# Latent attention: the causal mask of the row maxima moved from mask matmuls into VectorE's maximum pass

## The chip, the cores and the metric

The kernel runs on one core of one Trainium2 chip. The metric is the device time of one execution in microseconds; the time before is a median over three runs. A core has five engines that run their own instruction lists and meet through semaphores: TensorE (PE in the profile, with its weight loads listed apart as PEld), VectorE (DVE), ScalarE (ACT), GpSimd (POOL) and SyncE (SP, here the issuer of most DMAs). Matmul results land in PSUM; VectorE and ScalarE can read them there.

## The reference

The program is one decoder layer on x of shape [8, 512, 256]: causal latent attention with 16 heads, then a mixed causal and cross attention, then a routed mixture of experts. The change touches the first part alone, which the reference writes as

```python
attn = jnp.einsum('bqhd,bkhd->bhqk', q_blhd, k_blhd) / jnp.sqrt(jnp.asarray(HD, dtype=x_bld.dtype))
...
mask = (jnp.arange(l)[None, :] <= jnp.arange(l)[:, None])[None, None]
...
attn = jax.nn.softmax(jnp.where(mask, attn, neg_inf), axis=-1)
y_blhd = jnp.einsum('bhqk,bkhd->bqhd', attn, v_blhd)
```

A softmax row needs its maximum over the keys that the mask lets through. Of this maximum the change speaks.

## The kernel before, in words

The stages run one after the other: preparation, projections (`latent_stage`), `latent_attention`, projections for the next attention, mixed attention, routing, experts. Between two stages all engines meet.

`latent_attention` runs 64 steps (`STEPS`): 8 sequences times 8 pairs of heads. The list of every engine is written out step by step (`steps`), with no loop at run time. One step has, on PE, for each of 4 key tiles j of 128 keys (`scores`, L753 and L754) the transposed scores of both heads of the pair, keys on the partitions and queries along the columns; query tiles ahead of the diagonal are left out, so j has 512, 384, 256 or 128 columns. L753 carries the high parts, L754 the low parts and, in one extra row, minus the maximum of every query row, so that ScalarE can apply the exponential straight from PSUM (L697). GpSimd then zeroes the upper triangle of the diagonal block (L608) and adds the probabilities over j (L619). PE multiplies probabilities and values (`values`, L764) and, with a matrix of ones, sums the rows (`sums`, L773). VectorE takes the reciprocals of the sums in four pieces (L664).

The maxima of the rows are needed before the scores, so they are made two steps ahead, by a second set of score matmuls with queries on the partitions. That is the list `MAXIMA` of six jobs, and one more, `TURN`, which transposes the finished maxima of the next step (L737) for the DMA that puts them into the extra row:

- `("both", t)`, t = 0 and 1: one query tile of both heads in one PSUM bank, two matmuls of 128 (t = 1: 256) columns (L725), then one mask matmul of 256 columns (L728);
- `("one", t, h)`, t = 2 and 3, h = 0 and 1: one matmul of 384 (512) columns (L733), then one mask matmul of 128 columns (L734).

A mask matmul multiplies the bf16 identity by `mask_n`, which is 0 up to the diagonal and -1e30 beyond it, and adds this to the diagonal block of the scores in PSUM. Then VectorE reduces the job's columns to minus their maximum: one reduction over both heads for `both` (L650), one for each `one` (L655).

The jobs alternate between two PSUM slots (`pM`). In `max_job` PE waits, before job n, until VectorE has read job n - 2 (`job_read`); in `read_max` VectorE waits until PE has made job n (`job_done`). In PE's list one job follows each head's scores (`one()`), so the jobs of a step stand in the order both 0, both 1, turn, one 2, one 2, one 3, one 3. On VectorE the last four jobs of a step are followed by one piece each of the reciprocals of the step before. So the six masks of a step stand at these places of PE's list, which the text below calls by letters:

- A: behind both 0, ahead of the scores L753 with 512 columns;
- B: behind both 1, ahead of the values L764;
- C: behind the first one 2, ahead of the values L764;
- D: behind the second one 2, ahead of L753 with 256 columns;
- E: behind the first one 3, ahead of L764;
- F: behind the second one 3, ahead of L753 with 128 columns.

62 of the 64 steps make maxima (two steps ahead); those of the first two steps are made in an opening (`OPENING`), ahead of all scores. SyncE loads queries three steps ahead and moves the turned maxima; ScalarE also copies values and stores results.

Of the kernel before, what the change touches and what calls it, by code (L numbers as in the profile page):

```python
# [5 lines left out]
F32 = mybir.dt.float32  # L6
# [4 lines left out]
ALU = mybir.AluOpType  # L11
ACT = mybir.ActivationFunctionType
AX = mybir.AxisListType
# [483 lines left out]
def latent_attention(nc, g):  # L497
# [4 lines left out]
    with ExitStack() as ctx:  # L502
# [14 lines left out]
        acc = [r.sb(f"b_acc_{k}", [P, 2, S - P], F32) for k in range(2)]  # L517
        y = [r.sb(f"b_y_{k}", [P, S], F32) for k in range(2)]
        rec = [r.sb(f"b_rec_{k}", [P, S], F32) for k in range(2)]
        pM = r.ps("b_pM", [P, 2, S])  # L520
        pS = r.ps("b_pS", [P, 2, 2, S])
        pY = r.ps("b_pY", [P, 2, S])
# [115 lines left out]
        @block.vector  # L638
        def _(dve):
            for k in range(K):  # L640
                nc.vector.memset(q2[k][LD:R, :, :].bitcast(F32), 0.0)
            for k in range(KB):
                last = nc.vector.memset(k2[k][LD:R + 1, :].bitcast(F32), 1.0)
            last.then_inc(ones_set, 1)

            def read_max(k, job, number, slot):
                dve.wait_ge(job_done, number + 1)
                if job[0] == "both":
                    w = P * (job[1] + 1)
                    nc.vector.tensor_reduce(negm[k][:, job[1]:2 * TT:TT], pM[:, slot, 0:2 * w].rearrange("p (h n) -> p h n", h=2),  # L650
                                            AX.X, ALU.max, negate=True).then_inc(job_read, 1)
                elif job[0] == "one":
                    t, h = job[1:]
                    c = h * TT + t
                    nc.vector.tensor_reduce(negm[k][:, c:c + 1], pM[:, slot, 0:P * (t + 1)], AX.X, ALU.max,  # L655
                                            negate=True).then_inc(job_read, 1)
                else:
                    nc.vector.tensor_copy(mT[k][:, :], pM[0:2 * TT, slot, 0:P]).then_inc(job_read, 1)

            def reciprocals(it, k, piece):  # L660
                if piece == 0:
                    dve.wait_ge(sums_done, it + 1)
                part = slice(piece * S // PIECES, (piece + 1) * S // PIECES)
                nc.vector.reciprocal(rec[k % 2][:, part], pY[:, 1, part]).then_inc(rec_done, 1)  # L664

            for number, (k, job) in enumerate(OPENING):
                read_max(k, job, number, number % 2)

            def body(it, k, follow):
                jobs = step_jobs(follow)  # L670
                for n in range(len(MAXIMA) + 1):
                    if n < len(jobs):
                        job = jobs[n]
                        read_max((k + 1) % K if job == TURN else (k + 2) % K, job, first_job(it) + n, (first_job(k) + n) % 2)
                    piece = n - (len(MAXIMA) + 1 - PIECES)
                    if piece >= 0 and it > 0:
                        reciprocals(it - 1, (k - 1) % K, piece)

            steps(body)
            for piece in range(PIECES):  # L680
                reciprocals(STEPS - 1, K - 1, piece)
# [28 lines left out]
        @block.tensor  # L710
        def _(pe):
            def max_job(it, k, job, number, slot):

                b = keys(it)
                if job == MAXIMA[0]:
                    pe.wait_ge(q_in[k], (it // K + 1) * 16 * LOADS)
                    if it % PAIRS == 0:
                        pe.wait_ge(keys_in[b], (it // PAIRS // KB + 1) * 16 * LOADS)
                if number >= 2:
                    pe.wait_ge(job_read, number - 1)  # L720
                if job[0] == "both":
                    t = job[1]
                    w = P * (t + 1)
                    for h in range(2):
                        nc.tensor.matmul(pM[:, slot, h * w:(h + 1) * w], q1[k][:, h, t * P:(t + 1) * P], k1[b][:, 0:w],  # L725
                                         start=h == 0, stop=False, skip_group_check=True)
                    diagonal = pM[:, slot, 0:2 * w].rearrange("p (h n) -> p h n", h=2)[:, :, P * t:w]
                    nc.tensor.matmul(diagonal, g["identb"][:, :], g["mask_n"][:, :].unsqueeze(1).broadcast_to([P, 2, P]),  # L728
                                     start=False, stop=True, skip_group_check=True).then_inc(job_done, 1)
                elif job[0] == "one":  # L730
                    t, h = job[1:]
                    w = P * (t + 1)
                    nc.tensor.matmul(pM[:, slot, 0:w], q1[k][:, h, t * P:(t + 1) * P], k1[b][:, 0:w], start=True, stop=False)  # L733
                    nc.tensor.matmul(pM[:, slot, P * t:w], g["identb"][:, :], g["mask_n"][:, :],  # L734
                                     start=False, stop=True).then_inc(job_done, 1)
                else:
                    nc.tensor.transpose(pM[0:2 * TT, slot, 0:P], negm[k][:, :], g["ident"][:, :]).then_inc(job_done, 1)  # L737

            for number, (k, job) in enumerate(OPENING):
                if job == TURN:  # L740
                    pe.wait_ge(job_read, len(MAXIMA))
                max_job(k, k, job, number, number % 2)

            def scores(it, k, j, then):

                if j == 0:
                    pe.wait_ge(ones_set, 1)
                    pe.wait_ge(row_in[k % 2], (it // 2) * 16 + 16)
                at_least(pe, exp_done, it * TT + j - 1)
                b = keys(it)  # L750
                for h in range(2):
                    out = pS[:, j % 2, h, P * j:S]
                    nc.tensor.matmul(out, k1[b][:, P * j:P * (j + 1)], q1[k][:, h, P * j:S], start=True, stop=False)  # L753
                    last = nc.tensor.matmul(out, k2[b][:, P * j:P * (j + 1)], q2[k][:, h, P * j:S], start=False, stop=True)  # L754
                    if h == 1:
                        last.then_inc(st_done, 1)
                    then()

            def values(it, k, j):
                pe.wait_ge(cut_done, it * TT + j + 1)  # L760
                if j == 0:
                    at_least(pe, y_ready, it)
                for h in range(2):
                    last = nc.tensor.matmul(pY[h * LD:(h + 1) * LD, 0, P * j:S], v[keys(it)][:, j, :], prob[k % 2][:, j, h, P * j:S],  # L764
                                            start=j == 0, stop=j == TT - 1)
                last.then_inc(pv_done, 1)

            def sums(it, k):
                pe.wait_ge(acc_done, it * ADDS + ADDS)
                at_least(pe, rec_done, PIECES * it)  # L770
                for lo, hi, src in ((0, P, prob[k % 2][:, 0, :, 0:P]), (P, S, acc[k % 2][:, :, :])):
                    for h in range(2):
                        last = nc.tensor.matmul(pY[h * LD:(h + 1) * LD, 1, lo:hi], g["ones"][:, 0:LD], src[:, h, :],  # L773
                                                start=True, stop=True)
                last.then_inc(sums_done, 1)

            def body(it, k, follow):
                jobs = step_jobs(follow)
                made = 0

                def one():

                    nonlocal made
                    if made < len(jobs):
                        job = jobs[made]
                        ahead = 1 if job == TURN else 2
                        if job == TURN and made == 0:
                            pe.wait_ge(job_read, first_job(it))
                        max_job(it + ahead, (k + ahead) % K, job, first_job(it) + made, (first_job(k) + made) % 2)
                    made += 1  # L790

                for j in range(TT):
                    scores(it, k, j, one)
                    if j >= 2:
                        values(it, k, j - 2)
                    elif it > 0:
                        values(it - 1, (k - 1) % K, j + 2)
                        if j == 1:
                            sums(it - 1, (k - 1) % K)

            steps(body)
            for j in range(TT - 2, TT):
                values(STEPS - 1, K - 1, j)
            sums(STEPS - 1, K - 1)
# [1186 lines left out]
```

## Time and profile before

| what | value |
|---|---|
| median of 3 runs | 3107.26 us (3102.22 to 3108.26) |
| the profiled execution, its own time | 3123.41 us |
| its span on the core | 3121.6 us |
| its mean granted TensorE clock | 0.937 |
| busy in the span: PE, PEld, DVE, ACT, POOL | 2810.3, 1646.6, 2129.1, 1566.5, 678.8 us |
| latent attention, first maximum matmul to last scores | 201.1 to 776.8 us |
| reductions of the maxima there (L650, L655), 64 steps | 128 and 256 instructions |
| mask matmuls there (L728, L734) | 128 and 256 instructions |

The profile is of one execution. Busy times overlap between engines, so only the engine that is never idle in a stretch sets its length. A matmul's record begins when it is at the head of the queue, and its end is modelled; the distance between the starts of two neighbours says more than a duration. The rows on which the prediction rests stand in a section of their own below.

### The profile page before, as it was taken

To read this page: it belongs to the slowest core of one execution; us is meant where nothing else is said; L and a number is where in the kernel's file an instruction comes from. 1 tells how busy PE (TensorE), PEld (TensorE's weight loads), DVE (VectorE), ACT (ScalarE), POOL (GpSimd) and SP (SyncE) were. 2 spreads that over 40 slices of the span, in tenths; PEclk is the share of its full clock that TensorE was granted. 3 is DMA by queue.
4 is the path that set the end of the run, shared out by engine and by line. 5 is a ranking of instruction groups with operands and counts; after the bars stand their busy time and mean duration, and the time that the engine had idled before them with its cause. 6 is when DMAs were issued, how large, how long until landed. Compare 5 with 4: busy or idle time off the path is not lost. (4 is left out here: it accounts for less than half of the span.)

```text
span 3121.6 us, 49673 instructions
## 1 busy us (share of the span) xinstructions
PE 2810.3 (90%) x18338; PEld 1646.6 (53%) x18338; DVE 2129.1 (68%) x4420; ACT 1566.5 (50%) x2101; POOL 678.8 (22%) x729
## 2 busy tenths in 40 slices
PE   6979999999788986999999999999999999753497
PEld 5755556555556653444444444444444444343486
DVE  5757777777354455788788878878887887266453
ACT  1423333333122220777777777777777777510232
POOL 0017777777000001000000000000000000033232
PEclk8989999999899995899999999999999999866799
DMA  5874444443689987433443343344334332221243
GB/s 199 303 223 125 123 128 127 126 122 92 212 297 305 309 268 166 90 73 72 92 84 74 79 94 75 70 91 85 71 81 95 74 71 48 78 78 42 61 123 64
DMA packets 276610, 389.28 MB, mean 125 GB/s; under 512 B 50605, under 2 KB 166667, under 8 KB 272176
## 3 DMA queue, kind: packets, MB, share of 16 engines
q1 hardware_dynamic: 258544, 358.11, 42.7%
q0 software_dynamic: 8640, 11.58, 1.8%
q10 hardware_dynamic: 9216, 16.78, 1.4%
q8 instruction: 134, 2.20, 0.3%
q14 instruction: 76, 0.62, 0.1%
HBM read 225.33 MB, written 164.86 MB: 125 GB/s over the span
## 5 line engine op out<-in xcount | busy, mean ns | idle before, releaser
L1356 ACT ACTIVATE d_prob<-d_pS 128x1024 f32<-128x1024 f32 (+4 forms) x1088 | 1002.8, 953 | 403.9 <-PE d_pS L1444 217.6
L1287 DVE TENSOR_REDUCE d_part<-d_pM 128x1 f32<-128x512 f32 x1040 | 674.2, 686 | 69.6 <-PE d_pM L1415 47.6
L1462 PE MATMUL d_pY<-d_prob,d_v 128*32 128x512 f32 (+4 forms) x4352 | 551.1, 579 | 0.6 <-ACT d_prob L1356 0.6
L1444 PE MATMUL d_pS<-d_qc,d_kc 49*128 49x512 f32 (+1 forms) x1664 | 537.8, 459 | 8.3 <-ACT d_prob L1356 8.3
L1415 PE MATMUL d_pM<-d_kc,d_qc 48*128 48x512 f32 x1288 | 524.4, 467 | 11.5 <-DMA d_kc<-c1h 4.7
L697 ACT ACTIVATE b_prob<-b_pS 128x1024 f32<-128x1024 f32 (+3 forms) x256 | 180.3, 704 | 381.6 <-PE b_pS L754 381.6
L1415 PEld LDWEIGHTS d_pM<-d_kc,d_qc 48*128 48x128 f32 x1288 | 232.6, 191 | 217.0 <-DVE d_part L1287 140.0
L664 DVE RECIPROCAL b_rec<-b_pY 128x128 f32<-128x128 f32 x256 | 241.0, 944 | 50.8 <-PE b_pY L773 50.8
L1444 PEld LDWEIGHTS d_pS<-d_qc,d_kc 49*128 49x128 f32 (+1 forms) x1664 | 247.8, 184 | 40.4 <-ACT d_prob L1356 29.4
L1256 POOL TENSOR_TENSOR d_z<-d_z,d_mean 128x256 f32<-128x256 f32 x32 | 23.5, 734 | 870.8 <-DVEq L1322 870.8
L753 PE MATMUL b_pS<-b_q,b_k 128*128 128x512 f32 (+3 forms) x512 | 206.5, 404 | 0.0
L1293 DVE CUSTOM_DVE_ANT_0 d_larger<-d_pM,d_rise 128x512 f32<-128x512 f32 x248 | 171.6, 692 | 43.5 <-DVE d_part L1287 32.5
L764 PE MATMUL b_pY<-b_prob,b_v 128*64 128x512 f32 (+3 forms) x1024 | 194.1, 458 | 0.7 <-POOL b_prob L608 0.7
L1282 DVE TENSOR_REDUCE d_negm<-d_pM 128x1 f32<-128x384 f32 (+1 forms) x256 | 153.7, 622 | 46.8 <-PE d_pM L1402 33.7
L1247 POOL TENSOR_TENSOR d_kd<-d_kc 128x1024 fp32r<-128x1024 f32 x31 | 73.6, 2375 | 508.6 <-DMA d_kc<-c1h 508.6
L753 PEld LDWEIGHTS b_pS<-b_q,b_k 128*128 128x128 f32 x512 | 99.2, 194 | 157.1 <-ACT b_prob L697 89.6
L608 POOL TENSOR_SCALAR_AFFINE_SELECT b_prob<-b_prob 128x256 f32<-128x256 f32 x256 | 104.3, 407 | 319.1 <-ACT b_prob L697 312.5
L754 PE MATMUL b_pS<-b_q,b_k 97*128 97x512 f32 (+3 forms) x512 | 166.3, 325 | 0.0
L655 DVE TENSOR_REDUCE b_negm<-b_pM 128x1 f32<-128x384 f32 (+1 forms) x256 | 148.4, 580 | 23.4 <-PE b_pM L734 23.0
L1462 PEld LDWEIGHTS d_pY<-d_prob,d_v 128*32 128x32 f32 (+1 forms) x4352 | 86.2, 108 | 139.3 <-issue 108.0
L1349 ACT ACTIVATE d_rise<-d_pM 128x512 f32<-128x512 f32 x248 | 148.4, 598 | 0.2 <-PE d_pM L1409 0.2
L619 POOL TENSOR_TENSOR b_acc<-b_acc,b_prob 128x512 f32<-128x512 f32 (+1 forms) x128 | 128.8, 1006 | 10.7
(262 smaller groups left out, 4979.4 us busy)
## 6 DMA issues: line engine op xcount, KB each, us to landing
b_q<-q0h SPq DMA_DIRECT2D x128, 256.0 KB, 3.9
d_v<-v SPq DMA_DIRECT2D x32, 1024.0 KB
d_kc<-c1h SPq DMA_DIRECT2D x128, 200.2 KB, 7.1
v<-c_vx SPq DMA_DIRECT2D x32, 768.0 KB
q0h<-a_qh SPq DMA_DIRECT2D x16, 1024.0 KB, 4.6
q0l<-a_ql SPq DMA_DIRECT2D x16, 1024.0 KB, 7.5
b_q<-q0l SPq DMA_DIRECT2D x64, 256.0 KB, 4.2
z<-b_z ACTq DMA_DIRECT2D x64, 256.0 KB, 2.0
```

The source lines that it names most:

```text
L664: nc.vector.reciprocal(rec[k % 2][:, part], pY[:, 1, part]).then_inc(rec_done, 1)
L697: nc.scalar.activation(prob[k % 2][:, j, :, P * j:S], pS[:, j % 2, :, P * j:S], ACT.Exp, scale=HD ** -0.5).then_inc(exp_done, 1)
L753: nc.tensor.matmul(out, k1[b][:, P * j:P * (j + 1)], q1[k][:, h, P * j:S], start=True, stop=False)
L754: last = nc.tensor.matmul(out, k2[b][:, P * j:P * (j + 1)], q2[k][:, h, P * j:S], start=False, stop=True)
L764: last = nc.tensor.matmul(pY[h * LD:(h + 1) * LD, 0, P * j:S], v[keys(it)][:, j, :], prob[k % 2][:, j, h, P * j:S], start=j == 0, stop=j = ...
L1282: nc.vector.tensor_reduce(negm[k][:, c:c + 1], pM[:, slot, 0:P * (t + 1)], AX.X, ALU.max, negate=True).then_inc(job_read, 1)
L1287: nc.vector.tensor_reduce(part[k][:, c, n:n + 1], pM[:, slot, :], AX.X, ALU.max, negate=True).then_inc(job_read, 1)
L1293: nc.vector.tensor_tensor_reduce(larger[:, :], pM[:, slot, :], rise[:, x % RISES, :], -1.0, FAR, ALU.add, ALU.min, part[k][:, c, 1:2]).the ...
L1356: nc.scalar.activation(prob[0:n, prob_slot(it, c), 2 * j:2 * j + 2, lo:S], pS[0:n, j, :, lo:S], ACT.Exp, scale=HW ** -0.5).then_inc(exp_do ...
L1415: nc.tensor.matmul(pM[:, slot, :], qc[k][half(a, PARTS), j, t * P:(t + 1) * P], kc[k][half(a, PARTS), j, n * S:(n + 1) * S], start=True, s ...
L1444: last = nc.tensor.matmul(pS[0:n, j, a, lo:S], keys[k][half(a, PARTS + 1), j, b * P:b * P + n], qry[k][half(a, PARTS + 1), j, lo:S], start ...
L1462: last = nc.tensor.matmul(pY[32 * h:32 * h + 32, lo:S], v[k][0:n, c, 32 * h:32 * h + 32], prob[0:n, prob_slot(it, c), h, lo:S], start=j == ...
```

## The change

The mask matmuls L728 and L734 go; the score matmuls of the maxima close their own accumulation groups. VectorE gets a tile `future` [128, 512]: zeros, and in its last 128 columns `mask_n`, filled once ahead of the steps. Each reduction becomes `masked_max`: a custom VectorE pass that adds scores (PSUM) and the last w columns of `future` (SBUF), multiplies by -1, writes the result to a tile `masked` that nobody reads, and keeps the smallest value, which is minus the maximum. An instruction that reads the accumulator out follows each pass. `both` jobs, until now one reduction over two heads, take two passes, one for each head. (In the reduction of the 384 columns of a query tile the mask lies in the last 128 of them, hence the slice `S - w:S`.) The number 3.0e38 is the start value of the minimum.

```diff
@@ -517,6 +517,9 @@
         acc = [r.sb(f"b_acc_{k}", [P, 2, S - P], F32) for k in range(2)]
         y = [r.sb(f"b_y_{k}", [P, S], F32) for k in range(2)]
         rec = [r.sb(f"b_rec_{k}", [P, S], F32) for k in range(2)]
+        FAR = 3.0e38
+        future = r.sb("b_future", [P, S], F32)
+        masked = r.sb("b_masked", [P, 2, S], F32)
         pM = r.ps("b_pM", [P, 2, S])
         pS = r.ps("b_pS", [P, 2, 2, S])
         pY = r.ps("b_pY", [P, 2, S])
@@ -642,18 +645,26 @@
             for k in range(KB):
                 last = nc.vector.memset(k2[k][LD:R + 1, :].bitcast(F32), 1.0)
             last.then_inc(ones_set, 1)
+            nc.vector.memset(future[:, 0:S - P], 0.0)
+            nc.vector.tensor_copy(future[:, S - P:S], g["mask_n"][:, :]).then_inc(ones_set, 1)
+            dve.wait_ge(ones_set, 2)
+
+            def masked_max(out, slot, lo, hi):
+
+                w = hi - lo
+                return nc.vector.tensor_tensor_reduce(masked[:, slot, lo:hi], pM[:, slot, lo:hi], future[:, S - w:S], -1.0, FAR,
+                                                      ALU.add, ALU.min, out)
 
             def read_max(k, job, number, slot):
                 dve.wait_ge(job_done, number + 1)
                 if job[0] == "both":
-                    w = P * (job[1] + 1)
-                    nc.vector.tensor_reduce(negm[k][:, job[1]:2 * TT:TT], pM[:, slot, 0:2 * w].rearrange("p (h n) -> p h n", h=2),
-                                            AX.X, ALU.max, negate=True).then_inc(job_read, 1)
+                    t, w = job[1], P * (job[1] + 1)
+                    masked_max(negm[k][:, t:t + 1], slot, 0, w)
+                    masked_max(negm[k][:, TT + t:TT + t + 1], slot, w, 2 * w).then_inc(job_read, 1)
                 elif job[0] == "one":
                     t, h = job[1:]
                     c = h * TT + t
-                    nc.vector.tensor_reduce(negm[k][:, c:c + 1], pM[:, slot, 0:P * (t + 1)], AX.X, ALU.max,
-                                            negate=True).then_inc(job_read, 1)
+                    masked_max(negm[k][:, c:c + 1], slot, 0, P * (t + 1)).then_inc(job_read, 1)
                 else:
                     nc.vector.tensor_copy(mT[k][:, :], pM[0:2 * TT, slot, 0:P]).then_inc(job_read, 1)
 
@@ -722,17 +733,13 @@
                     t = job[1]
                     w = P * (t + 1)
                     for h in range(2):
-                        nc.tensor.matmul(pM[:, slot, h * w:(h + 1) * w], q1[k][:, h, t * P:(t + 1) * P], k1[b][:, 0:w],
-                                         start=h == 0, stop=False, skip_group_check=True)
-                    diagonal = pM[:, slot, 0:2 * w].rearrange("p (h n) -> p h n", h=2)[:, :, P * t:w]
-                    nc.tensor.matmul(diagonal, g["identb"][:, :], g["mask_n"][:, :].unsqueeze(1).broadcast_to([P, 2, P]),
-                                     start=False, stop=True, skip_group_check=True).then_inc(job_done, 1)
+                        last = nc.tensor.matmul(pM[:, slot, h * w:(h + 1) * w], q1[k][:, h, t * P:(t + 1) * P], k1[b][:, 0:w],
+                                         start=True, stop=True)
+                    last.then_inc(job_done, 1)
                 elif job[0] == "one":
                     t, h = job[1:]
                     w = P * (t + 1)
-                    nc.tensor.matmul(pM[:, slot, 0:w], q1[k][:, h, t * P:(t + 1) * P], k1[b][:, 0:w], start=True, stop=False)
-                    nc.tensor.matmul(pM[:, slot, P * t:w], g["identb"][:, :], g["mask_n"][:, :],
-                                     start=False, stop=True).then_inc(job_done, 1)
+                    nc.tensor.matmul(pM[:, slot, 0:w], q1[k][:, h, t * P:(t + 1) * P], k1[b][:, 0:w], start=True, stop=True).then_inc(job_done, 1)
                 else:
                     nc.tensor.transpose(pM[0:2 * TT, slot, 0:P], negm[k][:, :], g["ident"][:, :]).then_inc(job_done, 1)
```

On PE, around places D and E (L753/L754 are the scores, L733 a maximum job, L734 its mask, L764 the values), before:

```order
L753 MATMUL b_pS<-b_q_2,b_k_0 128x256
L754 MATMUL b_pS<-b_q_2,b_k_0 128x256
L733 MATMUL b_pM<-b_k_0,b_q_0 128x384
L734 MATMUL b_pM<-mask_n,identb 128x128
L753 MATMUL b_pS<-b_q_2,b_k_0 128x256
L754 MATMUL b_pS<-b_q_2,b_k_0 128x256
L733 MATMUL b_pM<-b_k_0,b_q_0 128x512
L734 MATMUL b_pM<-mask_n,identb 128x128
L764 MATMUL b_pY<-b_prob,b_v 64x512 x2
```

and now (lines have moved: L760/L761 scores, L742 the job, L771 the values):

```order
L760 MATMUL b_pS<-b_q_2,b_k_0 128x256
L761 MATMUL b_pS<-b_q_2,b_k_0 128x256
L742 MATMUL b_pM<-b_k_0,b_q_0 128x384
L760 MATMUL b_pS<-b_q_2,b_k_0 128x256
L761 MATMUL b_pS<-b_q_2,b_k_0 128x256
L742 MATMUL b_pM<-b_k_0,b_q_0 128x512
L771 MATMUL b_pY<-b_prob,b_v 64x512 x2
```

Nothing else has moved on PE: the masks are gone and their neighbours stand side by side. On VectorE, from the first piece of the reciprocals to both 1 of the next step, before:

```order
L664 RECIPROCAL b_rec<-b_pY 128x128 [waits b_sums_done]
L655 TENSOR_REDUCE b_negm<-b_pM 128x1 [waits b_job_done]
L664 RECIPROCAL b_rec<-b_pY 128x128
L655 TENSOR_REDUCE b_negm<-b_pM 128x1 [waits b_job_done]
L664 RECIPROCAL b_rec<-b_pY 128x128
L655 TENSOR_REDUCE b_negm<-b_pM 128x1 [waits b_job_done]
L664 RECIPROCAL b_rec<-b_pY 128x128
L650 TENSOR_REDUCE b_negm<-b_pM 128x2 [waits b_job_done] x2
```

and now, from the third piece on (L675 the reciprocals; L655 is the new helper's line, `ISA` with two inputs the masked pass, `ISA` with none the accumulator's reading):

```order
L675 RECIPROCAL b_rec<-b_pY 128x128
L655 ISA b_masked,b_negm<-b_pM,b_future 128x512 [waits b_job_done]
L655 ISA b_negm 128x1
L675 RECIPROCAL b_rec<-b_pY 128x128
L655 ISA b_masked,b_negm<-b_pM,b_future 128x128 [waits b_job_done]
L655 ISA b_negm 128x1
L655 ISA b_masked,b_negm<-b_pM,b_future 128x128
L655 ISA b_negm 128x1
L655 ISA b_masked,b_negm<-b_pM,b_future 128x256 [waits b_job_done]
L655 ISA b_negm 128x1
L655 ISA b_masked,b_negm<-b_pM,b_future 128x256
L655 ISA b_negm 128x1
```

The order of jobs and reciprocals is the old one; six reductions of a step have become eight passes and eight readings of the accumulator. ScalarE, GpSimd and SyncE keep their lists.

## Rows read from the trace of the kernel before

**Rows 1.** Busy time by stretch; x counts instructions, then granted clock, DMA share, GB/s
```profile
200.00:211.00 11.00, 8.79 (x28) 5.74 (x28) 6.28 (x12) 0.00 (x0) 0.00 (x0) 0.50 0.81 172
211.00:227.00 16.00, 16.00 (x84) 10.71 (x85) 8.44 (x16) 5.63 (x8) 7.69 (x10) 0.82 0.37 95
227.00:770.00 543.00, 543.00 (x3351) 323.12 (x3347) 422.62 (x669) 201.72 (x306) 408.62 (x490) 1.00 0.44 123
```
**Rows 2.** Waits, 227 to 770 us: who waited for whom, total us, times, longest
```profile
PEld b_pS L753 <- ACT b_prob L697: 86.8, 123, 0.8
...
PEld b_pM L734 <- issue: 28.7, 181, 0.2
```
**Rows 3.** Timeline of PE, one step: start us, duration us, engine, line, operation
```profile
505.57 0.50 PE L753 MATMUL b_pS<-b_q,b_k 128*128 128x512 f32 x1
...
506.14 0.34 PE L725 MATMUL b_pM<-b_k,b_q 128*128 128x128 f32 x2
506.32 0.28 PE L728 MATMUL b_pM<-mask_n,identb 128*128 128x256 bf16 x1
...
506.67 0.40 PE L754 MATMUL b_pS<-b_q,b_k 97*128 97x512 f32 x1
...
510.78 0.34 PE L733 MATMUL b_pM<-b_k,b_q 128*128 128x384 f32 x1
510.96 0.23 PE L734 MATMUL b_pM<-mask_n,identb 128*128 128x128 bf16 x1
...
511.20 0.28 PE L754 MATMUL b_pS<-b_q,b_k 97*128 97x256 f32 x1
511.33 0.39 PE L733 MATMUL b_pM<-b_k,b_q 128*128 128x512 f32 x1
511.56 0.23 PE L734 MATMUL b_pM<-mask_n,identb 128*128 128x128 bf16 x1
511.72 1.08 PE L764 MATMUL b_pY<-b_prob,b_v 128*64 128x512 f32 x4
...
514.48 0.50 PE L753 MATMUL b_pS<-b_q,b_k 128*128 128x512 f32 x1
```
**Rows 4.** Timeline of PEld (weight loads), the same step
```profile
508.69 0.19 PEld L733 LDWEIGHTS b_pM<-b_k,b_q 128*128 128x128 f32 x1
...
510.96 0.10 PEld L734 LDWEIGHTS b_pM<-mask_n,identb 128*128 128x128 bf16 x1
510.97 0.20 PEld L753 LDWEIGHTS b_pS<-b_q,b_k 128*128 128x128 f32 x1
511.09 0.19 PEld L754 LDWEIGHTS b_pS<-b_q,b_k 97*128 97x128 f32 x1
```
**Rows 5.** Timeline of DVE, the same step
```profile
510.56 0.96 DVE L664 RECIPROCAL b_rec<-b_pY 128x128 f32<-128x128 f32 x1 [0.68 <-PE b_pY L773]
511.43 0.50 DVE L655 TENSOR_REDUCE b_negm<-b_pM 128x1 f32<-128x384 f32 x1
511.84 0.94 DVE L664 RECIPROCAL b_rec<-b_pY 128x128 f32<-128x128 f32 x1
512.70 0.63 DVE L655 TENSOR_REDUCE b_negm<-b_pM 128x1 f32<-128x512 f32 x1
513.25 0.94 DVE L664 RECIPROCAL b_rec<-b_pY 128x128 f32<-128x128 f32 x1
...
515.55 0.43 DVE L650 TENSOR_REDUCE b_negm<-b_pM 128x2 f32<-128x256 f32 x1
516.38 0.69 DVE L650 TENSOR_REDUCE b_negm<-b_pM 128x2 f32<-128x512 f32 x1 [0.40 <-PE b_pM L728]
```
**Rows 6.** Timeline of DVE in the later mixed-attention stage, at a masked pass
```profile
1517.78 0.69 DVE L1293 CUSTOM_DVE_ANT_0 d_larger<-d_pM,d_rise 128x512 f32<-128x512 f32 x1 [0.17 <-DVE d_part L1287]
1518.40 0.08 DVE L1293 DVE_READ_ACCUMULATOR2_ANT d_part<- 128x1 f32 x1
1518.40 1.28 DVE L1287 TENSOR_REDUCE d_part<-d_pM 128x1 f32<-128x512 f32 x2
```

## The prediction

> **What bounds the kernel now.** The change lies in one stage, so I read the busy times by stretch first. From 227 to 770 us PE is busy for 543.00 of 543.00 us at the full granted clock, 1.00 (2.4 GHz), VectorE for 422.62, GpSimd for 408.62, ScalarE for 201.72 [rows 1]. In the waits of this stretch no row has PE's matmuls waiting; the two rows of its weight loads stand beside a PE that is still busy with earlier matmuls [rows 2]. The timeline of one step confirms it: the first scores of two neighbouring steps start at 505.57 and 514.48 us, 8.91 us apart [rows 3]; the 543 us are 61 such steps. So a step lasts as long as PE's list, and what leaves that list is won, until another loop through VectorE becomes longer. Both are worked out below. Outside the 62 steps with maxima only the opening has masks.
>
> **What the change removes: six mask matmuls a step, 1024 columns.** A duration is no price here, since records overlap. I price each place by when the next matmul could start without the mask.
>
> - D: the job L733 (384 columns) starts at 510.78, its mask at 510.96, the second score matmul L754 behind it at 511.20 [rows 3]. The mask's weights are loaded only at 510.96, when the job has streamed; the load for L753 follows at 510.97, and the next at 511.09, so .11 to .12 of it lie bare beside a mask of only 128 columns [rows 4]. Without the mask that load fits under the job's own .18, as f32 loads behind f32 jobs do, and L753 needs only its 256 columns. A job of 512 columns takes .23 (511.33 to 511.56), one of 384 takes .18 [rows 3]: .05 for 128 columns, so L754 would start at 510.96 + .11 = 511.07. Saved: .13. F is the same with other sizes: .13.
> - E: the mask starts at 511.56, lasts .23, and the values L764 start at 511.72, .07 ahead of the mask's modelled end. Behind the job itself (511.33 + .39) that would be 511.65 [rows 3]. Saved: .07. C is the same, .07; B has 128 columns more, .12.
> - A: the mask starts at 506.32, L754 behind the next scores at 506.67 [rows 3]. The two jobs ahead have only 128 columns each, so L753's load can't hide wholly: it would start some .05 ahead of 506.32 (the second job's streaming), take .11, then 512 columns take .21: L754 at 506.59. Saved: .08.
>
> The sum is .08 + .12 + .07 + .13 + .07 + .13 = .60 us a step, PE's list then lasts 8.31. Bounds: the columns alone, 8 times .05, are .40; all loads and columns laid end to end, six times .10 more [rows 4], are 1.00. I stay with .60, since it comes from the starts of real neighbours. The rule "Back-to-back issue gap" in the Trainium skill's page "TensorE: Matmul & The Clock Gate" gives an isolated matmul columns / 2.4 GHz plus 2.5 ns: .056 for 128 columns, .109 for 256, an estimate of .44 us a step and 27 us in all, where the rows give 37; the page itself says that with weight loads in the stream the gap is longer, and rows 4 agree.
>
> **What it adds on VectorE.** The masked pass is in the trace already, in mixed attention: with 512 columns its main instruction starts at 1517.78, the reading of the accumulator at 1518.40, .62 later, and the next reduction in the same hundredth, 1518.40 [rows 6]. The reading lasts .08, but holds nobody up. A reduction of 512 columns ahead of a reciprocal occupies .55 (512.70 to 513.25), one of 384 .41 (511.43 to 511.84) [rows 5]: .14 per 128 columns. So a masked pass takes .07 more than a reduction: .62, .48, .34 and .20 for 512, 384, 256 and 128 columns. Writing the tile nobody reads is in these times.
>
> VectorE has 78% of the stretch busy [rows 1], but its work comes in one run, and two loops go through it.
>
> - Loop 1: sums on PE, reciprocal, one 2, reciprocal, one 3, reciprocal, one 3 read, then PE may make both 1. Three reciprocals of .87 (510.56 to 511.43 [rows 5]) and passes of .48, .62 and .62 with the last reading's .08 make 4.41, and waking PE .05 (below). The weights of both 1 are loaded as the scores ahead of it start, 506.67 [rows 3]; from there to the first reciprocal, 510.56, PE needs 3.89, without B and C 3.70. Together 8.16.
> - Loop 2, the longer: from the first reciprocal to both 0 are now 4.99 us (510.56 to 515.55) [rows 5]; three passes add 3 x .07, so 5.20. Both 0 is now 2 x .20 instead of .43, both 1 2 x .34 instead of .69, and .08 for the last reading: 6.36. Then PE may load the next one 2; waking it costs between 0 and .17 (the idle time ahead of the masked pass in rows 6), I take .05. From that load, 508.69 [rows 4], to the first reciprocal, 510.56, PE now needs 1.87, without mask C 1.80. Together 8.21. Before it was 4.99 + .83 + .69 + .05 + 1.87 = 8.43 against 8.91, so .48 us of slack.
>
> So the step is the longer of 8.31 (PE) and 8.21 (VectorE's loop): PE still, by .10 us. The slack shrinks from .48 to .10, and spread over the 7 passes in the loop it is .014 for each.
>
> **What else moves.** The job order is the same, and so are the waits: no new semaphore in a step. If one 2 had to wait for both 1, everything on PE behind it (values, sums) would wait too, and VectorE's reciprocal for these. ScalarE (201.72 of 543.00) and GpSimd (408.62) [rows 1] get .6 us less a step, which for GpSimd is 6.7 of 8.31: enough. The reading of `future` from SBUF costs nothing where the pass in mixed attention reads such a tile too. Filling `future` (two short instructions) lies ahead of the first job, for which VectorE waits anyway: 0, at most 1 us if bare. The opening, 200 to 211 us at the lower clock level, .50, has PE busy for 8.79 of 11 us [rows 1], PE and VectorE in turns; its 12 masks are worth between 0 and 12 x .2 = 2.4; I take 1. The other stages are untouched and start earlier by the sum.
>
> **Sum.** 62 steps x .60 = 37.2, and 1 for the opening: 38 us. The profiled execution took 3123.41 us, of which 3121.6 is the span; it lies 16 us above the median of the runs, 3107.26. Against its own time this gives 3085, against the median **3069**.
>
> **The rivals.**
>
> 1. VectorE's loop takes over, with part of the gain kept. Each of the 7 passes needs e more than rows 6 say: the step is the longer of 8.31 and 8.21 + 7e. For e = .05 it is 8.56, 22 us saved with the opening: 3085; between .03 and .07 3077 to 3094. For it: a slack of .10 is small, and a masked pass behind a reciprocal stands nowhere in this trace. Against: rows 6 show the same pass with nothing lost.
> 2. Masks are worth their columns only: .40 a step, 25 us: 3081. For it: a weight load that I take for hidden may stay bare. Against: rows 4, where it hides as soon as the neighbour is long.
> 3. Slower: the passes run end to end. If the next instruction starts only when the accumulator has been read (.08) and the pass has lost its overlap too (.69 recorded against .62 occupied, .07), e is .15 or so, and the loop 8.21 + 7 x .15 = 9.26: .35 us over 8.91, 62 x .35 = 22 us slower, 3129. It decides from e = .10, where 8.21 + .70 meets the old 8.91. The Trainium skill's page "VectorE: DVE Perf Modes", section "The DRAIN you can't avoid", speaks for it: the next operation does not start until the pipe has emptied, and operations, not semaphores, are what to save. The rows are against that: 511.43 + .50 is 511.93, and the next reciprocal starts at 511.84 [rows 5]; the reading of the accumulator overlaps wholly [rows 6].
> 4. No change that can be measured: e near .10, or PE's new short waits cost the granted clock what the masks gave back. A stretch at half clock costs half its length; nothing in 227 to 770 us shows one.
>
> That the masks stay in some form is no rival: PE's list has none of them left.
>
> **How the numbers follow.** About .2% (6 us) is what a measurement of this kernel can tell from no change. My forecast, PE still sets the step (8.25 to 8.40, 3063 to 3073 and a few us of scatter): 0.60. Rival 1: 0.19. Rival 2: 0.08. Rival 3: 0.07. Rival 4: 0.06. Faster is forecast, 1 and 2: 0.87. The low end, 3057, is .72 a step saved (part of A's and B's loads hidden too) and a few us of scatter between runs, 3102.22 to 3108.26 now. The high end, 3091, takes in rival 2 and most of rival 1; rivals 3 and 4 and the rest of 1 are left out, some 2 in 10.
>
> **What would show it.** Right: starts of first scores some 8.31 us apart; PE without idle in the steps; masked passes of .69 and readings of .08 that overlap; waits of PE for VectorE's maxima of a few us in all. Rival 1: the wait of the first one 2, or of both 1, for VectorE's passes as a row of tens of us, and VectorE without idle ahead of the reciprocals. Rival 2: no such wait, and 8.5. Rival 3: starts of the next instruction .08 or more behind the accumulator's reading. What makes the prediction wrong is above all e: it is multiplied by 7 and by 62.

## The result and the profile after

| | before | changed |
|---|---|---|
| median, runs of the same chip | 3104.74 us (3102.12 to 3108.26, 4 runs) | 3080.3 us (3073.24 to 3082.44, 4 runs) |
| profiled execution, own time | 3123.41 us | 3079.45 us |
| its span, mean granted clock | 3121.6 us, 0.937 | 3077.7 us, 0.939 |
| time between the first scores of two steps | 8.91 us | 8.36 us |

The comparison gives a ratio of 0.9892, with a 95% interval of 0.9867 to 0.9917: 26 to 41 us less. (The two medians are 24 us apart, which is just outside that interval: single runs scatter by several us.) Faster by about 1%, as forecast, and inside the range.

The busy time by stretch, in the columns of [rows 1]:

```profile
200.00:211.00 11.00, 8.12 (x18) 4.67 (x19) 7.03 (x31) 0.00 (x0) 0.00 (x0) 0.50 0.84 181
211.00:227.00 16.00, 15.99 (x84) 9.92 (x82) 10.42 (x38) 6.12 (x9) 9.71 (x13) 0.90 0.41 107
227.00:730.00 503.00, 503.00 (x2949) 295.50 (x2949) 420.91 (x1265) 198.15 (x300) 398.48 (x482) 1.00 0.48 131
```

In the steps PE is still busy without a gap, at the full granted clock. VectorE is busier than before (84% of the stretch, 78% in [rows 1]), and has twice as many instructions in a step, but PE does not wait for it. The waits of the same stretch, in the columns of [rows 2], have three rows that matter here:

```profile
PEld b_pS L760 <- ACT b_prob L708: 84.6, 120, 0.8
...
PEld b_pY L771 <- POOL b_prob L611: 15.3, 60, 0.3
...
PEld b_pM L744 <- DVE b_negm L655: 0.4, 1, 0.4
```

The first stood there before, beside a busy PE. The second is new in name only: the weight load of the values stands where the mask's load stood in [rows 2]. The third is the one wait for VectorE's maxima, 0.4 us, once in 60 steps. A wait of tens of us, the sign of rival 1, is not there.

The timeline of PE, of one step from place D to place A of the step's end:

```profile
494.49 0.50 PE L760 MATMUL b_pS<-b_q,b_k 128*128 128x512 f32 x1
...
499.48 0.34 PE L742 MATMUL b_pM<-b_k,b_q 128*128 128x384 f32 x1
499.66 0.28 PE L760 MATMUL b_pS<-b_q,b_k 128*128 128x256 f32 x1
499.77 0.29 PE L761 MATMUL b_pS<-b_q,b_k 97*128 97x256 f32 x1
499.89 0.40 PE L742 MATMUL b_pM<-b_k,b_q 128*128 128x512 f32 x1
500.22 1.08 PE L771 MATMUL b_pY<-b_prob,b_v 128*64 128x512 f32 x4
...
502.85 0.50 PE L760 MATMUL b_pS<-b_q,b_k 128*128 128x512 f32 x1
503.18 0.40 PE L761 MATMUL b_pS<-b_q,b_k 97*128 97x512 f32 x1
503.43 0.34 PE L736 MATMUL b_pM<-b_k,b_q 128*128 128x128 f32 x2
503.60 0.47 PE L760 MATMUL b_pS<-b_q,b_k 128*128 128x512 f32 x1
503.91 0.41 PE L761 MATMUL b_pS<-b_q,b_k 97*128 97x512 f32 x1
```

Read against [rows 3], from the start of the job to the start of the second matmul behind it: at D 510.78 to 511.20 was .42, and is .29 (499.48 to 499.77), .13 less, as priced. At E 511.33 to 511.72 was .39, and is .33, .06 less (.07 priced). At A 506.14 to 506.67 was .53, and is .48 (503.43 to 503.91): .05 less, where the prediction gave .08. A whole step went from 8.91 to 8.36 (494.49 to 502.85).

The timeline of VectorE in the same step:

```profile
498.01 0.56 DVE L655 CUSTOM_DVE_ANT_0 b_masked<-b_pM,b_future 128x384 f32<-128x384 f32 x1 [0.26 <-PE b_pM L742]
498.49 0.08 DVE L655 DVE_READ_ACCUMULATOR2_ANT b_negm<- 128x1 f32 x1
499.25 0.96 DVE L675 RECIPROCAL b_rec<-b_pY 128x128 f32<-128x128 f32 x1 [0.68 <-PE b_pY L780]
500.12 0.50 DVE L655 CUSTOM_DVE_ANT_0 b_masked<-b_pM,b_future 128x384 f32<-128x384 f32 x1
500.54 0.09 DVE L655 DVE_READ_ACCUMULATOR2_ANT b_negm<- 128x1 f32 x1
500.54 0.95 DVE L675 RECIPROCAL b_rec<-b_pY 128x128 f32<-128x128 f32 x1
501.41 0.63 DVE L655 CUSTOM_DVE_ANT_0 b_masked<-b_pM,b_future 128x512 f32<-128x512 f32 x1
501.97 0.08 DVE L655 DVE_READ_ACCUMULATOR2_ANT b_negm<- 128x1 f32 x1
501.97 0.95 DVE L675 RECIPROCAL b_rec<-b_pY 128x128 f32<-128x128 f32 x1
...
504.97 0.42 DVE L655 CUSTOM_DVE_ANT_0 b_masked<-b_pM,b_future 128x256 f32<-128x256 f32 x1
505.31 0.08 DVE L655 DVE_READ_ACCUMULATOR2_ANT b_negm<- 128x1 f32 x1
```

Behind a reciprocal a masked pass of 384 columns occupies VectorE for .42 (500.12 to 500.54), one of 512 for .56 (501.41 to 501.97). The reductions took .41 and .55 in the same places [rows 5]. The reading of the accumulator starts together with the next instruction. So the pass costs nothing over the reduction there. The .07 that the prediction added came from [rows 6], where the pass starts after .17 of idle time; the first pass above, after .26 idle, shows the same: .48 for 384 columns (498.01 to 498.49) against .42.

### The profile page after: what moved, and what is told of

Its sections match the earlier page's. It is cut to its first block and busy times, and to the rows that moved or that the text cites. A ratio compares the mean times of both kernels' runs of the same rounds, so it can differ in the third digit from the quotient of the medians.

```text
span 3077.7 us, 49548 instructions
## 1 busy us (share of the span) xinstructions
PE 2764.8 (90%) x17954; PEld 1617.1 (53%) x17954; DVE 2132.1 (69%) x5062; ACT 1565.5 (51%) x2101; POOL 674.4 (22%) x729
## 5 line engine op out<-in xcount | busy, mean ns | idle before, releaser
L1363 ACT ACTIVATE d_prob<-d_pS 128x1024 f32<-128x1024 f32 (+4 forms) x1088 | 1002.4, 953 | 395.9 <-PE d_pS L1451 210.0
L1451 PE MATMUL d_pS<-d_qc,d_kc 49*128 49x512 f32 (+1 forms) x1664 | 536.9, 458 | 8.3 <-ACT d_prob L1363 8.3
L675 DVE RECIPROCAL b_rec<-b_pY 128x128 f32<-128x128 f32 x256 | 243.1, 952 | 50.0 <-PE b_pY L780 50.0
L1451 PEld LDWEIGHTS d_pS<-d_qc,d_kc 49*128 49x128 f32 (+1 forms) x1664 | 247.6, 183 | 40.2 <-ACT d_prob L1363 29.4
L655 DVE CUSTOM_DVE_ANT_0 b_masked<-b_pM,b_future 128x128 f32<-128x128 f32 (+3 forms) x512 | 220.9, 460 | 23.4 <-PE b_pM L742 17.5
L760 PE MATMUL b_pS<-b_q,b_k 128*128 128x512 f32 (+3 forms) x512 | 195.2, 382 | 0.0
L771 PE MATMUL b_pY<-b_prob,b_v 128*64 128x512 f32 (+3 forms) x1024 | 194.2, 458 | 0.7 <-POOL b_prob L611 0.7
L760 PEld LDWEIGHTS b_pS<-b_q,b_k 128*128 128x128 f32 x512 | 97.3, 190 | 157.2 <-ACT b_prob L708 89.6
L761 PE MATMUL b_pS<-b_q,b_k 97*128 97x512 f32 (+3 forms) x512 | 167.7, 328 | 0.0
```

The lines of the kernel that those rows point to most:

```text
L655: return nc.vector.tensor_tensor_reduce(masked[:, slot, lo:hi], pM[:, slot, lo:hi], future[:, S - w:S], -1.0, FAR, ALU.add, ALU.min, out)
L1363: nc.scalar.activation(prob[0:n, prob_slot(it, c), 2 * j:2 * j + 2, lo:S], pS[0:n, j, :, lo:S], ACT.Exp, scale=HW ** -0.5).then_inc(exp_do ...
L1451: last = nc.tensor.matmul(pS[0:n, j, a, lo:S], keys[k][half(a, PARTS + 1), j, b * P:b * P + n], qry[k][half(a, PARTS + 1), j, lo:S], start ...
```

## The experiments

The prediction's theory: PE's list sets the step; the masks' places in that list are all that the change is worth; VectorE's new work is hidden. Against it stand the rivals that VectorE takes part in the step's length, and that the gain is not where it was put.

**The changed kernel again.** No edit; more runs.

> The changed kernel again, for a closer ratio and the granted clock of each run. The steps of latent attention are 8.36 us in its trace instead of 8.91, so 62 steps give 34 us; if the rest of the program keeps its time, the ratio is 0.989. If stretches at half clock in the later mixed-attention stage differ between the runs (two of 6.8 us in this trace, five before), the runs scatter by some 3.4 us for each of them, and the ratio lies between 0.986 and 0.993.

Measured: 3082.25 us (3073.78 to 3085.09, 6 runs) against 3111.66 us (3099.9 to 3120.44, 11 runs) of the kernel before, ratio 0.9904 (0.9883 to 0.9925), 23 to 36 us less. The step is 8.36 again.

**No masks, plain reductions.** The kernel before with the mask matmuls taken out and nothing put in their place: the maxima then run over the masked keys of the diagonal block too.

```diff
-                    nc.tensor.matmul(pM[:, slot, 0:w], q1[k][:, h, t * P:(t + 1) * P], k1[b][:, 0:w], start=True, stop=False)
-                    nc.tensor.matmul(pM[:, slot, P * t:w], g["identb"][:, :], g["mask_n"][:, :],
-                                     start=False, stop=True).then_inc(job_done, 1)
+                    nc.tensor.matmul(pM[:, slot, 0:w], q1[k][:, h, t * P:(t + 1) * P], k1[b][:, 0:w], start=True, stop=True).then_inc(job_done, 1)
...
```

> Mask matmuls of the maxima gone, VectorE's plain reductions kept: the maximum then runs over all keys of the diagonal block, the masked ones too, which a softmax forgives as long as nothing underflows. Theory (PE's own list sets the step): 8.36 us as in the changed kernel, within 0.02, and the same time in all. Rival (VectorE's longer list stretches the step or place A): 8.31 us, 3 us less in all.

Measured: 3078.51 us (3068.74 to 3082.46, 6 runs), ratio 0.9888 (0.9867 to 0.9908); step 8.36. Its busy times, and its place A:

```profile
227.00:730.00 503.00, 503.00 (x2951) 295.54 (x2949) 411.95 (x663) 198.48 (x301) 397.68 (x482) 1.00 0.48 132
```
```profile
505.09 0.34 PE L725 MATMUL b_pM<-b_k,b_q 128*128 128x128 f32 x2
505.27 0.47 PE L749 MATMUL b_pS<-b_q,b_k 128*128 128x512 f32 x1
505.57 0.41 PE L750 MATMUL b_pS<-b_q,b_k 97*128 97x512 f32 x1
```

PE's list without masks takes 8.36 with either of VectorE's lists, of 663 instructions or of 1265. And place A takes .48 (505.09 to 505.57) without any masked pass on VectorE, so the .03 missing there belong to PE's own order, not to a wait.

**Both kinds of mask.** The changed kernel with the mask matmuls put back on PE; VectorE keeps its masked passes.

```diff
-                                         start=True, stop=True)
-                    last.then_inc(job_done, 1)
+                                         start=h == 0, stop=False, skip_group_check=True)
+                    diagonal = pM[:, slot, 0:2 * w].rearrange("p (h n) -> p h n", h=2)[:, :, P * t:w]
+                    nc.tensor.matmul(diagonal, g["identb"][:, :], g["mask_n"][:, :].unsqueeze(1).broadcast_to([P, 2, P]),
...
```

> VectorE's masked passes, and PE keeps its mask matmuls (masked twice). Theory: the passes cost nothing while PE sets the step: 8.91 us as before. Rival (the passes hold up PE, and part of the gain was lost to them): more than 8.95 us.

Measured: 3104.04 us in one run, step 8.91, as in the kernel before. With masks back on PE the passes add nothing to the step.

**Only the masks of both 0 and both 1 leave PE.** Places A and B without masks, C to F with them; VectorE as in the changed kernel.

```diff
-                    nc.tensor.matmul(pM[:, slot, 0:w], q1[k][:, h, t * P:(t + 1) * P], k1[b][:, 0:w], start=True, stop=True).then_inc(job_done, 1)
+                    nc.tensor.matmul(pM[:, slot, 0:w], q1[k][:, h, t * P:(t + 1) * P], k1[b][:, 0:w], start=True, stop=False)
+                    nc.tensor.matmul(pM[:, slot, P * t:w], g["identb"][:, :], g["mask_n"][:, :],
+                                     start=False, stop=True).then_inc(job_done, 1)
```

> Masked passes on VectorE for all, but only the two masks of 256 columns (places A and B) leave PE; the four of 128 columns stay. Theory (each mask costs what its neighbours leave bare; in the two traces A gave 0.04 and B 0.12 us): 8.75 us. Rival (a mask costs its columns; here half of 1024 go): half of 0.55 us, so 8.63 us.

Measured: 3105.8 us in one run, step 8.73. Two places are worth .17 of the .55, which is what A (.05) and B (.12) give in the changed kernel's trace, and not half of it, as their columns would have it. The gain adds up place by place; a limit set by VectorE would not do that.

**A dose of extra work on VectorE.** The changed kernel with one more reciprocal, of 32 or of 128 columns, ahead of the last piece, into a tile that nobody reads.

```diff
+                if piece == PIECES - 1:
+                    nc.vector.reciprocal(spare[:, 0:128], pY[:, 1, 0:128])
```

> The changed kernel with one more reciprocal a step on VectorE, of 32 columns, ahead of the last piece; its result is not used. In the changed kernel VectorE has read the second pass of both 1 at 505.40 us and PE loads the next job's weights at 505.81: 0.41 us, less 0.05 for waking, so 0.36 us of slack in a step of 8.36. A reciprocal of 32 columns should occupy some 0.27. Theory (two limits, the longer sets the step): 8.36 us, unchanged. Rival (each microsecond of VectorE in this run of work is paid): 8.63 us.

> The same with an extra reciprocal of 128 columns, 0.87 us. Theory: VectorE's loop is then 8.36 - 0.36 + 0.87 = 8.87 us and sets the step, with PE waiting for VectorE's passes ahead of the first one 2. Rival one (all of it is paid): 9.23 us. Rival two (VectorE has room for it, the loop does not exist): 8.36 us.

Measured: with 32 columns 3075.8 us in one run and a step of 8.36, unchanged; with 128 columns 3096.64 us in one run and a step of 8.73. The smaller dose is hidden whole, the larger one is paid in part, .37 of it. VectorE in the kernel with 32 columns, the dose and the last reading of its run:

```profile
503.39 0.35 DVE L677 RECIPROCAL b_spare<-b_pY 128x32 f32<-128x32 f32 x1
...
505.52 0.08 DVE L656 DVE_READ_ACCUMULATOR2_ANT b_negm<- 128x1 f32 x1
```

The run ends .21 later than in the changed kernel (505.52, there 505.31, from the same start at 503.39), and the step does not move: the .10 of slack that the prediction left VectorE was too little. VectorE and then PE's weight loads in the kernel with 128 columns:

```profile
499.35 0.96 DVE L678 RECIPROCAL b_rec<-b_pY 128x128 f32<-128x128 f32 x1 [0.68 <-PE b_pY L783]
...
503.49 0.95 DVE L677 RECIPROCAL b_spare<-b_pY 128x128 f32<-128x128 f32 x1
504.36 0.89 DVE L678 RECIPROCAL b_rec<-b_pY 128x128 f32<-128x128 f32 x1
505.17 0.23 DVE L656 CUSTOM_DVE_ANT_0 b_masked<-b_pM,b_future 128x128 f32<-128x128 f32 x1
...
506.23 0.08 DVE L656 DVE_READ_ACCUMULATOR2_ANT b_negm<- 128x1 f32 x1
...
508.09 0.96 DVE L678 RECIPROCAL b_rec<-b_pY 128x128 f32<-128x128 f32 x1 [0.68 <-PE b_pY L783]
```
```profile
506.36 0.18 PEld L745 LDWEIGHTS b_pM<-b_k,b_q 128*128 128x128 f32 x1 [0.38 <-DVE b_negm L656]
```

This is the prediction's loop 2, now closed: first reciprocal (499.35), VectorE's run to the last reading (506.23 + .08 = 506.31), .05 until PE loads the next one 2 (506.36, named as waiting for VectorE), and 1.73 of PE's work to the next first reciprocal (508.09). That is 8.74, the step. The two waits that the loop makes stand in the waits of this kernel, for the job and, on the way, for the turn, and nowhere in those of the changed kernel but for the 0.4 us above:

```profile
PEld b_pM L745 <- DVE b_negm L656: 22.5, 59, 0.4
...
PEld b_pM L747 <- DVE b_negm L656: 12.6, 58, 0.3
```

PE counts as busy for 504.45 of 508.00 us there (227 to 735 us), although it waits for VectorE in every step. A busy share of nearly 1 does not by itself tell that PE sets the step; the rows of the waits do.

The loop of the changed kernel follows, with the .05 and the 1.73 taken from this step: 499.25 to 505.31 on VectorE, .08 + .05, and 1.73: 7.92. So VectorE has a slack of 8.36 - 7.92 = .44. The dose of 128 columns lengthens VectorE's run by .81 (503.49 to 505.17 with it, 503.39 to 504.26 in the changed kernel), and .81 - .44 is the .37 measured. This sum closes because two of its terms come from the step that it explains; what the doses show by themselves is that .21 is hidden, that .81 is not, and that the waits appear where loop 2 has them. The expectation of 8.87 had used .87 for the dose and .36 for the slack. In the changed kernel the load of the next one 2 lies beside the scores ahead of it and stands 1.80 ahead of the first reciprocal (497.45 to 499.25); where it has to wait, it is 1.73, and the slack is .07 more.

**The same change in mixed attention.** That stage has mask matmuls in its maxima too (two of half the depth for each job, 24 in each of its 32 steps). One kernel moves them into masked passes there as well, keeping the change in latent attention:

```diff
-                    nc.vector.tensor_reduce(negm[k][:, c:c + 1], pM[:, slot, 0:P * (t + 1)], AX.X, ALU.max,
-                                            negate=True).then_inc(job_read, 1)
+                    masked_max(negm[k][:, c:c + 1], slot, 0, P * (t + 1)).then_inc(job_read, 1)
...
-                    for s in range(2):
-                        last = nc.tensor.matmul(pM[:, slot, P * t:w], g["id_half"][half(a, 64), s, :], g["mask_n_half"][half(a, 64), s, :],
-                                                start=False, stop=s == 1)
-                    last.then_inc(job_done, 1)
...
```

> The change's idea in mixed attention as well: the 24 mask matmuls of the self maxima of each of its 32 steps go, VectorE adds the mask in its passes (16 passes instead of 12 reductions). Bounds by the columns and loads found here (0.05 us for 128 columns, 0.03 for a mask's load): 2.4 us a step, 77 us in all, if nothing hides them; 0 if VectorE, for whose reads PE's loads there wait already, takes it back. Theory (PE, 99% busy there, sets the step): 30 to 77 us less than the changed kernel. Rival (VectorE's reads set it): within 10 us of the changed kernel, or slower by the passes, 16 x 0.02 to 0.1 us x 32, 10 to 50 us.

The other leaves the masks out of the maxima of both stages, with the plain reductions (the diff of the kernel without masks, and the removal above).

> No mask in any maximum, in both attentions, with the plain reductions of before: the maxima run over the masked keys of the diagonal block too. Theory: the gain of latent attention, 34 us, and that of PE in mixed attention without new work on VectorE, so at least as fast as the kernel with masked passes in both; 3000 to 3050 us. Rival (VectorE's reads set mixed attention): as the changed kernel, within 10 us.

Measured: 3048.81 us (3044.52 to 3054.0, 4 runs), ratio to the kernel before 0.9806 (0.9781 to 0.983), and 3048.79 us (3044.43 to 3050.93, 5 runs), ratio 0.9799 (0.9779 to 0.9818). Both medians lie some 30 us below those of the changed kernel, 3080.3 and 3082.25, which were taken in other comparisons. Mixed attention in the changed kernel and in the one with masked passes, in the columns of [rows 1]:

```profile
1212.00:2654.00 1442.00, 1426.60 (x11061) 682.26 (x11061) 1126.98 (x2200) 1115.96 (x1396) 111.45 (x92) 0.99 0.36 77
```
```profile
1212.00:2619.00 1407.00, 1385.82 (x10313) 625.84 (x10311) 1132.76 (x2820) 1114.99 (x1396) 111.75 (x92) 1.00 0.37 79
```

PE is busy for 41 us less, VectorE for 6 us more, and the stage is 35 us shorter. But these 35 are not all the masks'. One reduction joins the partial maxima once a step, so its starts give the length of a step; in the changed kernel and in the one with masked passes:

```profile
2124.12 0.22 DVE L1309 TENSOR_REDUCE d_negm<-d_part 128x16 f32<-128x64 f32 x1
2169.13 0.22 DVE L1309 TENSOR_REDUCE d_negm<-d_part 128x16 f32<-128x64 f32 x1
```
```profile
2139.96 0.22 DVE L1321 TENSOR_REDUCE d_negm<-d_part 128x16 f32<-128x64 f32 x1
2184.30 0.22 DVE L1321 TENSOR_REDUCE d_negm<-d_part 128x16 f32<-128x64 f32 x1
```

A step went from 45.01 to 44.34, .67 less, some 21 us in 32 steps; without any mask it is 44.24.

The rest, some 13 us, is the granted clock's. In the changed kernel's profile this stretch lies at half clock from 1212.0 to 1234.6 and in two later pieces of 6.8 us, in the other one from 1212.0 to 1213.6 and in one piece of 3.4: 31 us at half clock less. The first step alone, which holds most of that, took 54.61 us in the changed kernel and takes 45.61 here. A short first step doesn't need the masks to go: the kernel with both kinds of mask has the old mixed attention and one of 46.40.

So the expectation was met in the total time, with the clock's part in it, and not in the steps: 21 us is less than the 30 that it gave as the least, and the rival of VectorE's reads, which takes the gain back, is not refuted for the rest. Where the rest of the 2.4 us a step has gone was not tested; one wait that grew is that of the scores' loads for ScalarE's probabilities, from 31.4 to 58.8 us (L1451 and L1363 in the changed kernel, L1454 and L1375 in the one with masked passes). VectorE's masking costs .10 us a step here (44.34 against 44.24), 3 us that the total times can't tell.

## Why the prediction held, point by point

- **PE sets the step, and the masks leave it: right.** 503.00 of 503.00 us busy, and the same step of 8.36 whether VectorE masks or not.
- **The sum of the places, .60 a step: .55 measured.** The term that was mis-sized is A. The prediction let the scores' weight load start .05 ahead, take .11, and the 512 columns take .21. What stands in its place:

```profile
503.54 0.19 PEld L760 LDWEIGHTS b_pS<-b_q,b_k 128*128 128x128 f32 x1
503.65 0.19 PEld L761 LDWEIGHTS b_pS<-b_q,b_k 97*128 97x128 f32 x1
```

  These weight loads of the changed kernel are at place A. The load begins .11 behind the first of the two jobs (503.43), as I had it (506.27 was .13 behind 506.14); from it to the second score matmul (503.91) pass .37, not .11 + .21 = .32. That is a bare load of .11 (503.54 to 503.65) and .26 more until the second score matmul starts. The kernel before has .35 for the same stretch (from the load at 506.32 to L754 at 506.67), so the trace of before already spoke against .32. C, D and F came out as priced to .01, and B too; E lost .01.
- **The opening, 1 us: .9.** From the first maximum matmul to the first scores it took 10.28 us (201.09 to 211.37) and takes 9.40 (201.46 to 210.86). The first step took 9.19 and now takes 7.79, 1.40 less where a step saves .55. The other .85 go with the clock, which came back to the full level at 216.7 us before and at 214.1 now, after 27 us at half clock in both; over 211 to 227 us it went from .82 [rows 1] to .90. The masks do not decide that: in the kernel without masks and with plain reductions it came back at 217.3, and the first step took 8.48.
- **Sum: 38 us predicted, 35 in the traces.** From the first scores to the last the stage went from 559.5 to 524.9 us, 34.6, and the first scores start .5 us earlier; .85 of it is the clock's. 35 lies in both intervals, 26 to 41 and 23 to 36.
- **VectorE's loop, 8.21, .10 of slack: it is 7.92, .44 of slack.** Of the .29 too much, .19 are the three passes between the reciprocals: the stretch to both 0 was priced at 5.20 and is 5.01 (499.25 to 504.26), since such a pass costs no more than the reduction did; the price of +.07 came from a row with idle time ahead of it. The four passes of both 0 and both 1 with the last reading came out nearly as priced, 1.16, at 1.13 (504.26 to 505.39). The last .07 are PE's part of the loop, 1.73 and not 1.80. The loop itself, its places and the .05 for waking PE were right, as the dose showed.
- **Rival 1, VectorE's loop takes over: no.** It takes over only with more than .44 of extra work a step. **Rival 2, .40 a step: no**, the bare loads count, above all at D and F. **Rival 3, passes end to end: no**; 500.54 and 501.97 each stand twice above, once for the reading, once for the next instruction. The Trainium skill's page "VectorE: DVE Perf Modes", section "The DRAIN you can't avoid", says that the next operation waits for an empty pipe, though one that is not held starts earlier; these rows show the second case: the pass of 512 columns is recorded for .63, and the next instruction starts after .56. **Rival 4: no**, the clock in the steps stays at 1.00.
- **3069 against 3080.3.** Of the 11 us, 3 are the sum's. The rest is not explained by any step of it: the forecast started from a median of three, 3107.26, and the time of the untouched mixed attention scatters from execution to execution. From the first to the last of its values matmuls it took 1449.8 us in the profile of before, 1441.7 in both profiles of the changed kernel, and between 1433.4 and 1443.8 in the five other kernels that leave that stage alone. The traces show what differs. In all eight profiles of kernels with the old mixed attention a step takes 45.0 us (a few up to 45.4), except the first, with 46.4 to 54.7, the longer the more of it lies at half clock (25.5 us of it in before, 27.0 in the changed kernel, some 6 where it takes 46.4), and the steps with a stretch at half clock (below), with 48.1. The run times go the same way: the runs of before with the highest mean granted clock, 0.943, and with 0.938 took 3099.9 and 3118.2 to 3120.44 us. So these profiles differ in how long they run at half clock. That the 8 us come from there is likely, but not shown, since the runs of the medians left no profile; and why one execution is longer at half clock than another stays open.

## What to carry to other kernels

Where one engine is busy without a gap, price a removed instruction by the starts of its neighbours with and without it: weight loads that lie bare count as much as columns do. Price an added instruction from a row with the same neighbours: the same pass showed .06 more after idle time than behind a reciprocal, and three such errors were the largest part of what made a slack of .44 look like .10. And when a trick has paid in one stage, look for the same pattern in the next, but read its worth from the steps: the masks of mixed attention gave .67 us of a step of 45, while the stage's time in two profiles differed by more, for the clock.

## What the runs showed of the hardware that was not expected

- Reading the accumulator out costs VectorE nothing where another instruction follows: eight records of .08 a step, and no start moved by them. A second operand from SBUF, the addition and the written tile are all but free as well behind a reciprocal: .56 for 512 columns, where the plain reduction took .55.
- The granted clock falls in mixed attention for single stretches of 6.8 us (of 3.4 in the two kernels that change that stage). Two pieces of the changed kernel's profile, the second such a stretch, and two later pieces, busy times in the columns of [rows 1]:

```profile
1316.00:1319.90 3.90, 3.62 (x28) 1.88 (x32) 3.50 (x7) 3.29 (x5) 0.55 (x1) 1.00 0.61 177
1319.90:1326.70 6.80, 6.80 (x35) 2.78 (x31) 3.12 (x7) 4.00 (x5) 0.00 (x0) 0.51 1.02 145
...
1500.00:1503.00 3.00, 2.70 (x22) 1.42 (x25) 2.73 (x5) 3.00 (x5) 0.00 (x0) 1.00 0.64 187
1503.00:1506.80 3.80, 3.80 (x35) 1.67 (x32) 2.44 (x6) 3.79 (x5) 0.00 (x0) 1.00 0.97 169
```

  PE was idle for .28 us in the 3.9 us ahead of the fall (3.62 busy), and for .27 to .29 us in some 3 us ahead of every one of the nine stretches in the profiles of before and of the changed kernel (two of them). But the third row has as much idle time, .30, and the fourth no fall behind it, so the idle time alone doesn't decide; what else does stays open. At half the clock (1.2 GHz) such a stretch makes a step of 45.0 us last 48.1. The profile of before has five of them in that stage, both profiles of the changed kernel have two. Three fewer are 9 us of the difference between the spans, 3121.6 to 3077.7; the stage came out 8.1 shorter. Whoever takes the 44 us between the two profiled executions for the gain counts these too.
